# A transformer block on one core: the sum over tokens moved from VectorE and TensorE to TensorE alone

### Which function is being tuned?

```python
mod = (_silu(L0_c) @ L0_wmod).reshape(L0_c.shape[0], 6, 1, -1)      # sa, ca, ga, sb, cb, gb
h = _layernorm(x, axis=-1) * (1 + ca) + sa
Q, K, V = jnp.split(einsum('bsd,ed->bse', h, W_in) + b_in, 3, axis=-1)
Q = rope(Q, D // 2)
K = rope(K, D // 2)
A = jnp.sum(feature_map(K) * V, axis=-2)        # feature_map: K / max(norm of K, 1e-12)
Y = einsum('bsd,ed->bse', A[:, None, :] * Q, W_out) + b_out
x = x + ga * (Y + h)
h = _layernorm(x, axis=-1) * (1 + cb) + sb
x = x + gb * bitlinear(sigmoid(bitlinear(h, w1)) * bitlinear(h, w2), w3)   # weights quantised to -1, 0, 1
```

### Which lines change?

The running sums on VectorE and their addition on GpSimd are gone. All eight tiles are summed by one-column products on TensorE, pair by pair: pairs 0 and 1 after the first product of the queries, pair 2 after the second, pair 3 after the third. The rotated keys are written over the unrotated ones in `kv_in`, once their squares are summed, so one product per pair covers all 256 features.

```diff
-                nc.vector.tensor_tensor(kv[:, ts, ROT:], kv_in[:, ts, ROT:D], kv_in[:, ts, D + ROT:], ALU.mult
-                                        ).then_inc(kv_pass_ready, 1)
 
             def times_v(i):
-                s = slice(2 * i % 4, 2 * i % 4 + 2)
+                ts, s = slice(2 * i, 2 * i + 2), slice(2 * i % 4, 2 * i % 4 + 2)
                 dve.wait_ge(rope_k_parts, 3 * (i + 1))
-                nc.vector.tensor_tensor(kr[:, s, :, :], kc[:, s, :, :], ks[:, s, :, :], ALU.add
+                dve.wait_ge(squares_done, 2 * i + 2)
+                nc.vector.tensor_tensor(kv_in[:, ts, 0:ROT], kc[:, s, :, :].rearrange("p t a d -> p t (a d)"),
+                                        ks[:, s, :, :].rearrange("p t a d -> p t (a d)"), ALU.add
                                         ).then_inc(rope_k_ready, 1)
                 dve.wait_ge(rope_k_ready, i + 1)
-                nc.vector.tensor_tensor(kv[:, 2 * i:2 * i + 2, 0:ROT],
-                                        kr[:, s, :, :].rearrange("p t a d -> p t (a d)"),
-                                        kv_in[:, 2 * i:2 * i + 2, D:D + ROT], ALU.mult).then_inc(kv_rot_ready, 1)
-
-            def sum_kv(i):
...
+                nc.vector.tensor_tensor(kv[:, ts, :], kv_in[:, ts, 0:D], kv_in[:, ts, D:], ALU.mult
+                                        ).then_inc(kv_ready, 1)
...
-            sum_kv(0)
...
-            sum_kv(1)
...
-            sum_kv(2)
...
-            pool.wait_ge(kv_summed, TILES - 2)
-            nc.gpsimd.tensor_tensor(kv_sum[:, 0, :], kv_sum[:, 0, :], kv_sum[:, 1, :], ALU.add
-                                    ).then_inc(kv_total_ready, 1)
...
-            def a_columns():
+            def a_columns(i):
                 pe.wait_ge(g2_hi_ready, 1)
-                pe.wait_ge(kv_rot_ready, PAIRS)
-                pe.wait_ge(kv_pass_ready, PAIRS)
-                pe.wait_ge(rnorm_ready, PAIRS)
-                terms = [(kv[:, t, :], rnorm[:, t:t + 1]) for t in (TILES - 2, TILES - 1)]
-                terms += [(kv_sum[:, 0, :], ones[:, 0:1])]
...
+                pe.wait_ge(kv_ready, i + 1)
+                pe.wait_ge(rnorm_ready, i + 1)
+                for t in (2 * i, 2 * i + 1):
                     for m in range(KC):
-                        last = nc.tensor.matmul(bank[6][:, m:m + 1], products[:, m * P:(m + 1) * P], weights,
-                                                start=(i == 0 and m == 0), stop=(i == 2 and m == KC - 1))
-                last.then_inc(a_summed, 1)
+                        last = nc.tensor.matmul(bank[6][:, m:m + 1], kv[:, t, m * P:(m + 1) * P], rnorm[:, t:t + 1],
+                                                start=(t == 0 and m == 0), stop=(t == TILES - 1 and m == KC - 1))
+                if i == PAIRS - 1:
+                    last.then_inc(a_summed, 1)
...
             q_part(0, 0, q_rot_done)
+            a_columns(0)
+            a_columns(1)
             pe.wait_ge(mod_b_ready, 3)
             gamma(1)
             pe.wait_ge(rows_ready, 2)
             q_part(0, 1, q_pass_done)
+            a_columns(2)
             pe.wait_ge(kv_in_ready, 6)
             q_part(1, 0, q_rot_done)
-            a_columns()
+            a_columns(3)
             q_part(1, 1, q_pass_done)
```

More of the change, by code:

```diff
@@ L133, in adaln_block @@
         ks = early_sb("ks", [P, 4, 2, HALF])
-        kr = early_sb("kr", [P, 4, 2, HALF])
         kv = early_sb("kv", [P, TILES, D])
-        kv_sum = early_sb("kv_sum", [P, 2, D])
         g2_r = early_sb("g2_r", [33, D], F32R)
@@ L190, in adaln_block @@
         kv_done, kv_in_ready, squares_done = sem("kv_done"), sem("kv_in_ready"), sem("squares_done")
[L191 to L194, removed]
+        rope_k_parts, rope_k_ready, kv_ready = sem("rope_k_parts"), sem("rope_k_ready"), sem("kv_ready")
+        ssq_min_ready, rnorm_ready = sem("ssq_min_ready"), sem("rnorm_ready")
         a_summed, a_ready, wa_ready = sem("a_summed"), sem("a_ready"), sem("wa_ready")
@@ L808, in gamma @@
                                      ).then_inc(gamma_summed, 1)
-            def a_columns():
+            def a_columns(i):
                 pe.wait_ge(g2_hi_ready, 1)
-                pe.wait_ge(kv_rot_ready, PAIRS)
-                pe.wait_ge(kv_pass_ready, PAIRS)
-                pe.wait_ge(rnorm_ready, PAIRS)
-                terms = [(kv[:, t, :], rnorm[:, t:t + 1]) for t in (TILES - 2, TILES - 1)]
-                terms += [(kv_sum[:, 0, :], ones[:, 0:1])]
-                for i, (products, weights) in enumerate(terms):
-                    if i == 2:
-                        pe.wait_ge(kv_total_ready, 1)
+                pe.wait_ge(kv_ready, i + 1)
+                pe.wait_ge(rnorm_ready, i + 1)
+                for t in (2 * i, 2 * i + 1):
                     for m in range(KC):
-                        last = nc.tensor.matmul(bank[6][:, m:m + 1], products[:, m * P:(m + 1) * P], weights,
-                                                start=(i == 0 and m == 0), stop=(i == 2 and m == KC - 1))
-                last.then_inc(a_summed, 1)
+                        last = nc.tensor.matmul(bank[6][:, m:m + 1], kv[:, t, m * P:(m + 1) * P], rnorm[:, t:t + 1],
+                                                start=(t == 0 and m == 0), stop=(t == TILES - 1 and m == KC - 1))
+                if i == PAIRS - 1:
+                    last.then_inc(a_summed, 1)
             def keep_warm(dst, n):
```

### What did one profiled run look like?

One profiled execution on the slowest core, in us unless ns is written; L12 is line 12 of the kernel. 1 busy time (PEld: TensorE's weight loads), 2 busy tenths in 40 slices (PEclk: granted clock), 3 DMA queues, 4 the chain that ended last, 5 costly groups with the idle time before them and its releaser, 6 DMA issues.

```text
span 90.3 us, 1405 instructions
## 1 busy us (share of the span) xinstructions
PE 82.7 (92%) x461; PEld 69.9 (77%) x461; DVE 72.4 (80%) x185; ACT 50.1 (55%) x97; POOL 21.2 (24%) x37
## 2 busy tenths in 40 slices
PE   3989719999999999999999999999999999999950
PEld 3749318898888887877778799988887788999950
DVE  4057699945999999999958397985999999998670
ACT  2200826659999997959904143288977667700000
POOL 3012794430456415300031200346300000000000
PEclk9999555899999999999999999999999999999999
DMA  1699999999600000000000000000000000003341
GB/s 40 134 356 395 380 389 386 404 411 363 200 9 0 0 0 4 0 0 0 7 0 0 0 0 0 0 0 0 0 7 0 0 4 0 0 0 116 123 174 59
DMA packets 5307, 8.95 MB, mean 99 GB/s; under 512 B 818, under 2 KB 2738, under 8 KB 5300
## 3 DMA queue, kind: packets, MB, share of 16 engines
q1 hardware_dynamic: 4720, 8.78, 27.1%
q10 hardware_dynamic: 580, 0.07, 0.5%
HBM read 7.81 MB, written 1.05 MB: 98 GB/s over the span
## 4 chain that ended last, share of the span: by engine, by line
PE 51%; DVE 29%; DMA 7%; issue 4%; ACT 2%; POOL 2%; SPq 1%; DVEq 0%
PE bank L944 23%; PE bank L911 8%; DMA x<-x_in 7%; PE bank L986 6%; PE bank L993 5%; PE bank L907 5%; DVE hm_lo L437 5%; DVE xn L426 3%; DVE stats L411 2%; PE bank L759 2%; PE bank L900 2%; DVE ks L512 2%; DVE hm_hi L433 2%; DVE kc L509 2%; POOL rstd L686 2%
## 5 line engine op out<-in xcount | busy, mean ns | idle before, releaser
L944 PE MATMUL bank<-hm_hi,w12q 128*128 128x512 f32 (+1 forms) x52 | 14.8, 365 | 0.0
L944 PE MATMUL bank<-hm_lo,w12q 128*128 128x512 f32 (+1 forms) x52 | 14.4, 358 | 0.0
L686 POOL TENSOR_TENSOR rstd<-var_eps,minus_half 128x2 f32<-128x2 f32 x8 | 5.6, 697 | 28.5 <-DVE neg_mean L418 28.5
L281 ACT ACTIVATE hm<-bank,mod,scale 128x256 f32<-128x256 f32 x16 | 8.2, 563 | 7.4 <-PE bank L759 4.3
L986 PE MATMUL bank<-w3q,hid_hi 128*128 128x256 f32 x48 | 10.7, 283 | 0.0
L944 PEld LDWEIGHTS bank<-hm_lo,w12q 128*128 128x128 f32 x52 | 9.2, 187 | 1.6
L944 PEld LDWEIGHTS bank<-hm_hi,w12q 128*128 128x128 f32 x52 | 9.0, 188 | 1.4
L386 ACT ACTIVATE sig<-bank 128x512 f32<-128x512 f32 (+1 forms) x12 | 7.1, 594 | 5.1 <-PE bank L944 5.0
L993 PE MATMUL bank<-w3q,hid_lo 128*128 128x256 f32 x40 | 9.9, 283 | 0.0
L986 PEld LDWEIGHTS bank<-w3q,hid_hi 128*128 128x128 f32 x48 | 8.7, 192 | 0.0
L379 ACT ACTIVATE hid_hi<-hid 128x512 fp32r<-128x512 f32 (+1 forms) x12 | 7.6, 633 | 2.0 <-DVE hid L642 1.9
(11 more groups left out here) (107 smaller groups left out, 173.8 us busy)
## 6 DMA issues: line engine op xcount, KB each, us to landing
w<-w_t SPq DMA_DIRECT2D x2, 704.0 KB, 10.6
wm<-wmod SPq DMA_DIRECT2D x1, 768.0 KB, 12.2
out<-x SPq DMA_DIRECT2D x3, 256.0 KB, 2.1
w<-w_t SPq DMA_DIRECT2D x1, 640.0 KB, 12.3
x<-x_in SPq DMA_DIRECT2D x2, 256.0 KB, 5.4
wm<-wmod SPq DMA_DIRECT2D x1, 512.0 KB, 5.6
w_in<-w_in_t SPq DMA_DIRECT2D x1, 512.0 KB, 7.3
x<-x_in SPq DMA_DIRECT2D x1, 512.0 KB, 8.2
```

The costliest lines, as they stand in the source:

```text
L281: nc.scalar.activation(hm[:, k, pair_cols(i)], turn_bank[layer][i][:, k * 2 * P:(k + 1) * 2 * P], ACT.Identity, bias=mod[:, shift_c, k:k + ...
L686: nc.gpsimd.tensor_tensor(rstd[:, layer, pair], var_eps[:, layer, pair], minus_half[:, :], ALU.pow).then_inc(rstd_ready, 1)
L944: last = nc.tensor.matmul(up_bank[n % 3][m][:, cs], w12q[:, k, c0[m]:c0[m] + P], t[:, k, h * N + cs.start:h * N + cs.stop], start=(i == 0 ...
```

### What were the times without the change?

| | before |
|---|---|
| time, median of 3 (range) | 92.36 us (92.16 to 92.69) |
| profiled execution: time, span | 92.23 us, 90.3 us |
| TensorE matmul busy | 82.7 us (92%), 461 instructions |
| VectorE busy | 72.4 us (80%), 185 instructions |
| ScalarE busy | 50.1 us (55%), 97 instructions |
| GpSimd busy | 21.2 us (24%), 37 instructions |
| chain that ended last | TensorE 51%, VectorE 29%, DMA 7% |

### Faster or slower?

The kernel now needs 2.0% more time.

| | before | after |
|---|---|---|
| time, median of 4 (range) | 92.37 us (92.16 to 92.69) | 94.40 us (93.50 to 94.66) |
| ratio to before, 95% interval | | 1.0199 (1.0123 to 1.0276) |
| profiled execution: time, span | 92.23, 90.3 us | 94.59, 92.8 us |
| TensorE matmul busy | 82.7 us, 461 instructions | 84.8 us, 481 instructions |
| VectorE busy | 72.4 us, 185 instructions | 70.4 us, 175 instructions |

The change makes the kernel 2.0 us slower. Ratios leave out executions more than 1.5% above the fastest of their kernel, so they need not equal the quotient of the medians.

The account below looks back on a forecast made before the run. The prediction took TensorE to bound the kernel where the change acts: 92.36 us + 1.99 us of one-column products - 0.2 us from VectorE = 94.15 us, perhaps a tenth more for a switch; predicted 94.2 us, range 93.7 to 94.8 us.

Parts of the forecast that it names:

- TensorE bounds the kernel there, and a later start of the output is a later end: From the keys' products to the first output product, TensorE's rows were gapless; afterwards it stays busy up to 77 us.
- The count and its price: One-column products on TensorE: 12 instructions taking 1.25 us become four pairs of 0.81 us, 3.24 us, so 1.99 us more.
- VectorE's saving returns only the 0.1 to 0.2 us by which it held up the output: At the first output product: VectorE's output-weight scalings held TensorE up by 0.1 to 0.2 us at most, all that returns.
- The extra switch: On TensorE: one additional switch between kinds of products, perhaps a tenth of a us more.
- VectorE saves some 2.5 us: On VectorE: five to six small passes fall away, some 2.5 us by an estimate from their rows.
- Values and output weights ready in time: Keys' products ready when TensorE wants them; scaling of the output weights still fits behind the queries' last product.
- the case that I had put against the forecast: Small products hide in each other, VectorE was the limit: output 0.2 us sooner, about 92.1 us; chance of faster 0.03.

### Why was the prediction right?

I had forecast 94.2 us, with a range of 93.7 to 94.8 us; the measured median is 94.40 us against 92.37 us, a ratio of 1.020 (1.012 to 1.028). The main cause is TensorE's count of one-column instructions: 32 in place of 12, 3.31 us in place of 1.25 us, on the engine that sets the pace. With the sums moved to TensorE and nothing else of the change, the kernel took 94.55 us. The stretch from the first product of the queries to the first of the output was 9.77 us in that run, 9.78 us with the whole change, and 7.80 us before.

- **TensorE bounds the kernel there, and a later start of the output is a later end.** Right. From the first product of the output to the end of the span it takes 49.53 us after and 49.50 us before. Only its row was not quite without a gap before: TensorE stood free for 0.10 us just ahead of the output.
- **The count and its price.** I took two instructions a product and 0.81 us for a pair of tiles from the rows, so 3.24 us and 1.99 us more. Measured were 3.31 us and 2.06 us more. With tiles 0 to 3 left out of the sum (16 instructions fewer) the stretch fell to 7.98 us, so the price goes with the count.
- **VectorE's saving returns only the 0.1 to 0.2 us by which it held up the output.** Right. The time from the start of the two transposes to the first product of the output shrank from 0.48 to 0.31 us. VectorE's other gain became idle time: it waits 1.97 us for the sum.
- **The extra switch.** About 0.1 us expected. The third product of the queries, now behind one-column products, takes 1.49 us in place of 1.40 us. So the stretch grew by 2.06 + 0.09 - 0.17 = 1.98 us.
- **VectorE saves some 2.5 us.** This was over-sized: its busy time fell by 2.0 us (72.4 to 70.4 us). The six passes of the running sums add up to 2.6 us by their durations, but these overlap, and from start to start the passes took 2.1 us. One product over all 256 features in place of two brought nothing: with the new rotation alone VectorE was busy for 72.5 us. The error cost the forecast nothing, as that time is off the path.
- **Values and output weights ready in time.** Right. The values of the last pair stood ready at 36.0 us for 40.68 us, the scaled output weights at 42.74 us for 43.27 us.

What the rivals would have had: the case that I had put against the forecast, small products that hide in each other and an output 0.2 us sooner (92.1 us), did not come: a one-column instruction followed the one before it after 0.106 us, and the stretch grew by 1.98 us. With the new rotation alone and the old sums the stretch took 7.74 us, so VectorE's new order doesn't cost there. With all one-column products in one run ahead of the last product of the queries, the piece from the first product of the queries to their end took the same 7.99 us as with the change. That kernel's time, 96.14 us, was then raised by something else, the clock (below).

Not settled: the profiled execution after is 2.5 us longer in span, and 0.49 us of that lies ahead of the first product of the queries. Of these, 0.44 us are there by a product of TensorE at 19.58 us (19.14 us before), ahead of the first operation that the change touches, so they are not the change's work. The kernel with the new rotation alone had a median 0.5 us above before, with a stretch no longer than before. In its one profile, the slowest of ten executions, the surplus lies ahead of the change too. The granted clock from 8 to 19 us was 0.54 there against 0.69 before, but it was 0.84 in the kernel after, which also came later. What sets that early part, and whether the median has the same reason, isn't shown.

### What carries over to other kernels?

A product with one column is not small for TensorE: it pays for its weights, 0.1 us for each instruction with 128 columns of them, and here two instructions for each product of this type. Sums that another engine made off the path were cheaper here than such products on the engine that was busy without a gap. A chain of waits that runs through VectorE doesn't prove VectorE the limit; see how long the engine at the join had been free, here 0.17 us of 0.48 us.

### What did the runs show of the hardware?

**The price of a load.** With 64 in place of 128 columns of weights, a one-column instruction followed the next after 0.06 us in place of 0.106 us. The Trainium skill (TensorE: Matmul & The Clock Gate, the section on LDWEIGHTS) makes the time of a load the number of its columns of weights divided by 1.2, in ns; that is an estimate of 107 ns for 128 columns and of 53 ns for 64. The pace of this case agrees with the first and lies a little above the second. The record of a single load is longer, 0.19 us and 0.14 us, since in the trace each load begins before the last has ended.

**A switch to half weights was not loaded ahead.** With 64 columns in the one-column products and 128 in all others, the weight load stood idle for 0.36 us at each of the three switches from 128 columns to 64, and the first of these loads began together with its product (35.46 us). With 128 columns throughout, in the kernel after, it begins 0.23 us before the first product (34.75 and 34.98 us). Of some 1.6 us expected from half the weights only 0.87 us came back. Why such a load waits isn't shown.

**The clock can fall behind a run of one-column products.** With all 32 in one run, TensorE was busy for 3.49 of 3.49 us at a granted clock of 1.00 (2.4 GHz). Behind that run the clock went down to its lower level (1.2 GHz): it was 0.50 in each us from 42 to 48 us, with means of 0.68 and 0.62 in the two stretches up to 50 us, and equal products went from 0.63 to 1.05 us. With the same 32 instructions in three groups, with the queries' products between them, the clock stayed at 1.00, and the kernel took 94.40 us in place of 96.14 us. The Trainium skill (TensorE: Matmul & The Clock Gate, Part 1) describes the lower clock as the default and as the state after idling; this trace has it behind a row without a gap, and the measurement decides here.
